# Reordering GpSimd, VectorE and TensorE work inside one pipelined step of a linear-attention and expert block

## The diff under test

On GpSimd the power that makes the inverse root of the variance leaves `norm` for a function of its own, `root`, and at step 3 the order becomes: the addition of epsilon, `key_low(n, 2)`, then the power and the next block's first centring; at step 4 `key_low(n, 3)` likewise goes ahead of the next block's second centring. On VectorE the masking `blocks_out` leaves step 2, where it stood behind `k_feature(n, 1)` and `split_rest`, for step 1, behind the low half of tile 5. On TensorE `sum_kv` runs three steps behind the projection in place of two. On ScalarE `sums_out` moves from the end of step 2 to the start of step 3. No operation is added or removed.

```diff
@@ -721,6 +721,8 @@
                     pool.wait_ge(consts, 1)
                     pool.wait_ge(aggr_done, value)
                     g.tensor_scalar(veps[:, :], moments[:, :, 1], 1e-5, None, ALU.add).then_inc(veps_done, 1)
+
+                def root(n):
                     pool.wait_ge(veps_done, at(veps_done, n))
                     pool.wait_ge(rstd_done, at(rstd_done, n, -1))
                     g.tensor_tensor(rpow[:, :], veps[:, :], minus_half[:, :], ALU.pow).then_inc(rpow_done, 1)
@@ -734,6 +736,7 @@
 
                 later_consts()
                 norm(0)
+                root(0)
                 for j in range(HALF):
                     centre(0, j)
 
@@ -764,12 +767,16 @@
                             centre(n, HALF + 1 + j)
                         if nxt and j == HALF - 1:
                             norm(n + 1)
-                        if nxt and j >= HALF - 1:
+                        if nxt and j > HALF:
                             centre(n + 1, j - (HALF - 1))
                         if j > 0:
                             key_low(n, j - 1)
                         elif n > 0:
                             key_low(n - 1, NT - 1)
+                        if nxt and j == HALF - 1:
+                            root(n + 1)
+                        if nxt and j in (HALF - 1, HALF):
+                            centre(n + 1, j - (HALF - 1))
                         if n >= LAG and j in (1, 2, 5, 6):
                             add_bo(n - LAG, (1, 2, 5, 6).index(j))
                         if n > 0 and j == HALF:
@@ -871,6 +878,8 @@
                     m, s2, nxt = n - LAG, n >= LAG, n < NB - 1
                     scan = SCAN0 <= n < PIECE_NB + SCAN0
                     for j in range(NT):
+                        if j == 3 and n > 0:
+                            sums_out(n - 1)
                         if j < HALF:
                             high(n, j + HALF)
                         elif nxt and HALF < j < NT - 1:
@@ -891,8 +900,6 @@
                             gate_exp(n - 1, 1)
                         if j == 1 and n == 1:
                             bias_blocks_out()
-                        if j == 2 and n > 0:
-                            sums_out(n - 1)
                         if scan and j in (6, 7):
                             piece(n, j - 5)
                         if j in (2, 3):
@@ -1185,7 +1192,6 @@
                         if s2:
                             if j == 2:
                                 split_rest(m)
-                                blocks_out(m)
                             if j == 3:
                                 folded_out(m)
                             if j == 5:
@@ -1206,6 +1212,8 @@
                             low(n, j + HALF)
                         elif nxt and j > HALF:
                             low(n + 1, j - HALF - 1)
+                        if s2 and j == 1:
+                            blocks_out(m)
                         if j == 1 and n > 0:
                             gate_probs(n - 1, 1)
                         if j == 0 and n == 1:
@@ -1458,10 +1466,10 @@
                                 output(m, 2)
                         if j in (6, 7):
                             q_part(n, j - 4)
-                        if j >= 2:
-                            sum_kv(n, j - 2)
+                        if j >= 3:
+                            sum_kv(n, j - 3)
                         elif n > 0:
-                            sum_kv(n - 1, NT - 2 + j)
+                            sum_kv(n - 1, NT - 3 + j)
                         if s2:
                             if j == 4:
                                 reciprocals(m, 0)
@@ -1472,6 +1480,7 @@
                         output(m, 3)
                     if n == NB - 1:
                         denominators(m + 1)
+                        sum_kv(n, NT - 3)
                         sum_kv(n, NT - 2)
                         pe.wait_ge(k_done, at(k_done, n, NT - 1))
                         fold_v(m + 1, True)
```

## The computation

```python
xn = layernorm(x)                       # x: 16 x 1024 x 256, f32
# linear attention, 16 heads of 16
Q = elu(xn @ Wq.T + bq) + 1             # K the same: phi(K)
V = xn @ Wv.T + bv
KV = einsum('bshd,bshe->bhde', K, V);  K_sum = K.sum(axis=1)
Z = 1 / (einsum('bshd,bhd->bsh', Q, K_sum) + 1e-6)
attn = einsum('bshd,bhde,bsh->bshe', Q, KV, Z).reshape(b, s, 256) @ Wo.T + bo
# 8 experts, each takes its 256 best tokens of every sequence
probs = softmax(xn @ gate_w);  g, m = top_k(probs per expert, 256)
ffn = scatter_add(m, g * (gelu(xn[m] @ w1[e]) @ w2[e]))     # 256 -> 1024 -> 256
out = x + attn + ffn
```

## Baseline

| what | value |
|---|---|
| median of three runs | 1935.5 us |
| the profiled execution, its own time | 1936.62 us |
| its span in the trace | 1934.9 us |
| TensorE busy over the span | 1853.7 us (96%) |
| VectorE, ScalarE, GpSimd busy over the span | 1317.7, 1262.7, 1072.7 us |
| first and last masking of the 13 into `pD` between 100 and 600 us, start | 115.6 and 523.1 us |
| TensorE busy in a stretch of the second stage, 700 to 800 us | 100.00 of 100 us |
| mean granted TensorE clock over the span | 0.985 of full speed |

### Its profile

How to read it: one execution, slowest core, us unless ns; L and a number is a source line. 1 busy time by engine, 2 the same in 40 slices (tenths; PEclk the granted TensorE clock), 3 DMA queues, 4 the chain that set the end, 5 groups by cost and what they waited for, 6 DMA issues and landing times. The chain is left out here.

```text
span 1934.9 us, 39920 instructions
## 1 busy us (share of the span) xinstructions
PE 1853.7 (96%) x13916; PEld 1297.6 (67%) x13916; DVE 1317.7 (68%) x2665; ACT 1262.7 (65%) x2030; POOL 1072.7 (55%) x981
## 2 busy tenths in 40 slices
PE   5899989899989999999999999999999999999998
PEld 3576767667776666666666666666666666666666
DVE  6678888888876777755678876555555555555556
ACT  5887877666736666666666666666666666666664
POOL 6567667666644555554555555455455455455453
PEclk9999999989999999999999999999999999999999
DMA  7778787988946655666667676676666667676667
GB/s 189 204 199 260 180 245 210 229 206 213 249 129 164 139 122 120 136 167 162 164 141 182 156 183 154 159 174 148 173 157 176 157 151 185 149 184 159 172 128 218
DMA packets 449188, 338.27 MB, mean 175 GB/s; under 512 B 225043, under 2 KB 430614, under 8 KB 449046
## 3 DMA queue, kind: packets, MB, share of 16 engines
q1 hardware_dynamic: 383958, 253.84, 47.7%
q0 software_dynamic: 48864, 66.88, 19.0%
q10 hardware_dynamic: 16224, 15.73, 2.5%
HBM read 185.61 MB, written 100.40 MB: 148 GB/s over the span
## 5 line engine op out<-in xcount | busy, mean ns | idle before, releaser
L2002 PE MATMUL pY<-w2s,hid 128*128 128x256 f16 x6144 | 756.7, 273 | 1.9 <-DVE hid L1847 1.8
L1987 PE MATMUL pH<-xgT,w1s 128*128 128x512 f16 (+1 forms) x3120 | 747.7, 376 | 1.3 <-PEq L329 1.3
L2002 PEld LDWEIGHTS pY<-w2s,hid 128*128 128x128 f16 x6144 | 599.8, 98 | 181.8 <-DVE yo L1863 3.9
L1761 POOL DMA_INDIRECT acc<-yo,idx x254 | 406.5, 1600 | 516.0 <-DVE yo L1863 443.0
L1847 DVE SCALAR_TENSOR_TENSOR hid<-gel,cur,hid 128x512 f16<-128x512 f32 (+1 forms) x520 | 384.5, 740 | 448.4 <-ACT hid L1786 349.5
L1783 ACT ACTIVATE gel<-pH,cur 128x512 f32<-128x512 f32 (+1 forms) x520 | 353.9, 680 | 482.7 <-PE pH L1987 411.5
L1987 PEld LDWEIGHTS pH<-xgT,w1s 128*128 128x128 f16 x3120 | 305.2, 98 | 252.3 <-DMA xgT<-xg 1.6
L1786 ACT ACTIVATE hid<-gel,cur 128x512 f16<-128x512 f32 (+1 forms) x520 | 372.0, 715 | 17.1
L224 POOL DMA_INDIRECT xg<-table,idx x256 | 292.8, 1144 | 111.9 <-issue 59.0
L742 POOL TENSOR_TENSOR phk<-phik,phk 128x256 f16<-128x256 f32 x128 | 93.5, 731 | 169.4 <-ACT phk L832 169.3
L1863 DVE TENSOR_SCALAR yo<-pY,gains,cur 128x256 f32<-128x256 f32 x256 | 121.6, 537 | 13.8 <-PE pY L2002 12.3
(11 more groups left out here) (248 smaller groups left out, 2046.4 us busy)
## 6 DMA issues: line engine op xcount, KB each, us to landing
stage<-in_w SPq DMA_DIRECT2D x160, 512.0 KB, 5.0
xring<-in_x SPq DMA_DIRECT2D x16, 1024.0 KB, 6.5
x2ring<-in_x SPq DMA_DIRECT2D x16, 1024.0 KB, 6.8
table<-xhl SPq DMA_DIRECT2D x32, 512.0 KB, 4.1
mix<-x2ring SPq DMA_DIRECT2D x32, 512.0 KB
acc<-zeros SPq DMA_DIRECT2D x16, 1024.0 KB, 5.4
fmix<-mix SPq DMA_DIRECT2D x48, 256.0 KB
facc<-acc SPq DMA_DIRECT2D x48, 256.0 KB
```

The costliest lines, as they stand in the source:

```text
L1761: g.indirect_dma_start(acc, bass.IndirectOffsetOnAxis(ap=idx[q][:, s:s + 1], axis=0), yo[i][:, s, :], None, compute_op=ALU.add).then_inc(a ...
L1987: last = t.matmul(pH[hc % 4][:, tok], w[:, aw, c, hc * P:(hc + 1) * P], xgT[i][:, ad, c, tok], start=k == 0 and c == 0, stop=k == 2 and c ...
L2002: last = t.matmul(pY[s // 2][:, s % 2, :], hid[:, hc % 4, ad, s * P:(s + 1) * P], w[:, aw, hc, :], start=hc == 0 and k == 0 and s % 2 == 0 ...
```

## Measured

New time over old: 0.9911, so faster.

The kernel with the change takes 1916.49 us (median; 1915.56 to 1918.6) against 1934.41 us for the kernel before in the same comparison: a ratio of 0.9911, 95% interval 0.9894 to 0.9928, so about 18 us faster. The forecast was 1914 us.

A forecast was written before the change was run, and what follows sets the result against it. TensorE was taken as nearest to being the bound in the first stage, idle mainly in two waits: 27.4 + 16.0 = 43.4 us. Half was counted, 22 us: 1935.5 - 22 = 1913.5, predicted as 1914 us, range 1896 to 1932.

The forecast's parts named there:

- the half: First stage: of at most 43.4 us of TensorE's waits, 22 us counted as gain, since other waits should replace some.
- Two waits of TensorE would go: First stage: TensorE's waits for the masked matrix, 27.4 us, and phi's low half, 16.0 us; at most 43.4 us to gain.
- The early masking would cost little and save its wait: Masking ends at about 419.6, before TensorE wants it, so its 2.36 us wait goes; phi of tile 1 comes 0.42 us later.
- the delay of 0.42 us: Phi of tile 1 comes at about 421.8; TensorE reaches the projection needing its buffer at about 422.4, so little cost.
- The longer lag would take most of the 16.0 us: The later sum gives phi's low half a whole step more, so most of TensorE's 16.0 us wait should go.
- way to the slower side: Later sums hold x's halves and one bank longer; 1 us a block over 14 blocks, about 1950 us; slower 0.11.
- late normalising: In the slower case, x's halves and one bank held longer make the normalising of the next tiles start late.
- Waits for VectorE and the DMA engines would take the place of some: Taking 3 us from a 34.0 us block brings VectorE to about 94%, DMA engines (share 0.90) close to full.

## Review

### Why the prediction was right in its time and partly wrong in its reasons

**The main cause.** The kernel got about 18 us faster because the masking goes a step earlier while phi's low half no longer comes late. Without the early masking, the rest of the change took 1942.52 us, against 1916.49 us with it: the masking is worth about 25 us there. By itself it cost 16 us, because TensorE then stood 58.6 us in place of 16.0 for the low half, which GpSimd makes behind a power and a centring. With the GpSimd order alone the kernel took 1925.06 us, 8.6 us less than before, and with GpSimd order and masking 1902.5 us against 1935.11 us, about 33 us less. The third move, the sums at a lag of three steps, gave 14 to 15 us of that back. So the result is no sum of single effects (-8.6, +16 and, for the lag alone, +6 us). What frees the low half in the whole change is not settled. At a lag of two steps the GpSimd order does it. The lag alone takes TensorE's wait for the low half away too, and with the lag and the late masking the GpSimd order brought nothing (1939.83 us without it, 1942.52 with it); masking and lag without the GpSimd order were not tried.

**The time.** 1914 us was forecast, 1916.49 us measured, inside the range of 1896 to 1932. It was reached as half of 43.4 us of TensorE's waits; the half was a guess, and it met by coincidence a gain of 33 us less a loss of about 15 us.

**Two waits of TensorE would go.** They did: 27.4 us for the masked matrix and 16.0 us for phi's low half are no longer among its rows. Wrong is what was to follow, that about half of them would come off TensorE's waiting. All TensorE's waits up to 600 us were 72.0 us before and 70.8 us after; waits for q (18.1 us), for VectorE's product that the output needs (17.5 us) and for phi's buffers (9.3 us) came in their place. The 18 us show on TensorE as busy time instead, 18.3 us less for the same matmuls. A wait that ends earlier only lets the engine reach the next one.

**The early masking would cost little and save its wait.** It held beside the other two moves, and failed without them: the forecast's grounds for it did not need the others, yet alone the masking made the kernel 16 us slower. The forecast looked at the next projection, where the delay of 0.42 us was indeed harmless. It did not follow TensorE on to the sum of tile 2. There GpSimd does the power (1.67 us in the kernel before) and a centring (0.94 us) ahead of the low half, which it started 2.45 us after its input was ready. TensorE's wait for it grew from 16.0 to 58.6 us, and VectorE then waited 34.5 us for products that TensorE made behind that wait.

**The GpSimd order had no term in the sum.** The forecast put the low half's wait down to the lag alone. But with the GpSimd order alone that wait fell from 16.0 to 3.0 us, with no lag at all. This was the missing term: -8.6 us, and at a lag of two steps the condition for the masking's gain.

**The longer lag would take most of the 16.0 us.** With the lag alone that wait did go from TensorE's rows, but the time did not follow: the lag cost 6 us alone, about 16 us with the GpSimd order, and 14 to 15 us with both other moves. The prediction's way to the slower side named the mechanism, sums that leave a step later hold x's halves longer, and priced it at 1 us a block over 14 blocks, which is close to what was measured; it was taken as a rival where it was a part of the outcome. The way it cost time was another than late normalising: ScalarE works in order, and in step 6 it had to write a slot of x's halves that the later sum still held, ahead of reading q. It waited 36.3 us in all. With that one write put behind the reading of q, and the lag kept, the kernel took 1901.59 us: as much as the lag had taken came back, though the write itself now stands later still in ScalarE's order. Whether that move would also help with no longer lag was not tried. The Trainium skill, in "PSUM — Partial Sum Buffer", section "Engine vs sequencer instructions", says that the queues of ScalarE, VectorE and GpSimd are strictly first in, first out; the trace agrees: in the block looked at, ScalarE stood 2.52 us for the blocked write, and though q was ready for the last 0.85 us of them, it did the write first.

**Waits for VectorE and the DMA engines would take the place of some.** For VectorE that came true: the 17.5 and the 9.3 us above end with its work. The DMA engines added 3.5 us (the turned tiles). But neither was yet full. With the change VectorE was 91.76% busy between 300 and 400 us. With the blocked write moved it rose to 94.81% there, with the DMA engines at a share of 0.93, and the kernel still gained. What bounds a block at the 31 us of the two fastest kernels was not tested; in the one with the write moved, TensorE's largest wait is still the one for VectorE's product, 17.3 us.

**The clock was not in the forecast.** Before, TensorE's granted clock fell to half, 1.2 of 2.4 GHz, in twelve stretches between 100 and 600 us, eight of them behind the wait of 2.36 us for the masked matrix; after, in none, and the busy time of the same matmuls fell by 18.3 us. This looks like the whole gain, but a higher clock alone did not bring it. With every order as before and 1.1 us of extra matmuls in that gap, the clock rose to between 0.97 and 1.00 and the time stayed at 1934.55 us, since TensorE then waited longer for phi's low half (26.0 us in place of 16.0). The extra matmuls weigh on that run as well, and with the GpSimd order in place it was not tried, so it does not price the clock exactly. The Trainium skill, in "TensorE: Matmul & The Clock Gate", section "HAM oscillation — how this bites in real kernels", describes a loop whose TensorE waits in every tile and falls back to the low clock each time; the trace before agrees in kind, with a fall behind eight of the nine such waits between 200 and 500 us.

### What to carry to other kernels

In a pipeline of in-order engines, a row of waits says where an engine stands, not what the time would be without it: follow the engine to the next thing it will meet, and ask whether that producer has something less urgent ahead of it in its own order. Moves that look independent can have opposite signs alone and together, so a bundle is worth taking apart even when it gains: here leaving one of three moves out, or moving one operation past a blocked one, was worth almost as much again. When a consumer is put later, look for every writer that waits for the slot it frees, and for what stands behind that writer.

### What the runs showed of the hardware

A gap of TensorE can cost more than its own length. With the masking alone, 2.59 us of idle time in 3.00 us were followed by 7 us at a granted clock of 0.53, by our estimate 7 x 0.47 = 3.3 us of lost full speed, and VectorE, which waited for those products, was busy for only half of that stretch. Nor did a gap of the same size always bring a fall: with the GpSimd order and the lag, TensorE stood about 2.45 us in every block, but the clock stayed at 1.00 from 200 to 300 us and was 0.97 from 400 to 500 us. A gap of 2.91 us at the end of the first stage brought no fall in the whole change and one to half in the kernel with ScalarE's write moved.
